# FP4 unpacking split between VectorE and ScalarE and started in the setup, FFN statistics taken in the attention turns, and a new order of the turns

## The chip, the cores and the metric

The kernel runs on one core of a Trainium2 chip. The metric is the device time of one execution in microseconds. Engines are named as in the profile: PE is TensorE's matmul, PEld its weight load, DVE VectorE, ACT ScalarE, POOL GpSimd, SP SyncE, which here issues DMAs only. A PSUM bank is called `bank0` to `bank7` (6 and 7 as one tile, `bank67`).

## What is computed

One pre-norm decoder layer over x of 16 batches of 128 tokens by 512 features, all float32:

```python
x = x + _L0_attn_ref(_layernorm(x, axis=-1), L0_attn_Wqkv_w, L0_attn_Wqkv_b)
x = x + _L0_xattn_ref(_layernorm(x, axis=-1), ctx_512, ctx_512)
x = x + _L0_ffn_ref(_layernorm(x, axis=-1), L0_ffn_gate_up_packed, L0_ffn_gate_up_scales, L0_ffn_down_packed, L0_ffn_down_scales)
```

The first line is causal self-attention with 16 heads of 32 and rotary embedding. The second is attention of 32 query heads of 16 over 8 key/value heads taken straight from the context. The third is a gated FFN (512 to 1408 and back) whose output is divided by its root mean square. The FFN's weights are FP4: eight 4-bit codes in an int32 word, one float16 scale for each group of 128 inputs.

```python
nib = w[:, :, None] >> shifts & jnp.uint32(15)
vals = _FP4_LUT[nib.astype(jnp.int32)].reshape(out_f, in_p * 8)
s_full = jnp.repeat(s, group_size, axis=1)
return vals * s_full
```

## The kernel before

Everything stays in SBUF between one load and one store. There are three blocks, one behind the other; engines run their own instruction lists and wait for each other by counting semaphores (`Steps`), so the order written out for each engine is the order in which it works.

**Setup.** Constants, scales, words and the QKV weights are loaded by SP. PE transposes the scales and then the twelve 128x512 blocks of the QKV weights (L227); ACT writes each block's high half (`w_high`, L236) and DVE its low half (`w_low`, L250), so that a float32 product is made from three float16 matmuls.

**Attention turns.** Turn t, of 19 (0 to 18), works on four batches at once: projections and rotary of batch t, self-attention of a = t-1, the norm and queries of cross-attention of c = t-2, and cross-attention proper of d = t-3. Turns 0 to 3 and 15 to 18 are written out; turns 4 to 14 are a hardware loop, one code for eleven turns. `pe_turn`, `dve_turn`, `act_turn`, `pool_turn` and `sp_turn` hold the order of each engine. A step that several lines of the prediction speak of is the row of maxima: DVE takes four maxima of the self-attention scores (`self_max`, L695), PE transposes them (L530), ACT copies them to `max_rows` (L908), SP moves them by DMA into `q_stack` (L1012), and only then can PE compute the transposed scores (`self_scores_t`, L393 and L395). Cross-attention does the same with `xneg_max` (`cross_max` L703, `cross_scores` L416, transposed at L453, DMA L1008, `cross_scores_t` L423, exponentials L860, sums L429, output copy L904, transposes L539, then DVE's `inv2` and `att2` at L797 and L801). The first transposes of a turn are those of `xneg_max` (or of `z1`, L458, in turns 0 to 2); the times of turns below go from one such transpose to the next.

**FP4 unpacking.** The FFN's eleven tiles of 128 hidden features come in six batches of two (the last of one), in turns `BATCH_TURNS` = 0, 1, 2, 15, 16, 17. A batch is four code steps on DVE (`unpack(k)`: magnitude L721, sign L722, code L726), each a shift and mask of the words, put at four places of the turn; eight row instructions on DVE (`down_rows`, L735, codes times scale, 128x128 each); PE transposes of codes (L446) and rows (L438); and ACT copies of both into `v_gu` and `w_down`. SP loads the next batch's words once the last sign step is done.

**FFN input.** In turns 16, 17 and 18 the normalisation of batches 0 to 7 for the FFN is done as well (`extra_z`: three, three and two): `dve_stats` (bn_stats L616, aggregate, variance), a power on POOL, `dve_scale` (L628), transposes (L643), and high and low halves (ACT L649, DVE L654). Batches 8 to 15 are done inside the FFN block.

**FFN.** Four groups of four batches, eleven tiles each: gate and up matmuls (L1195, L1196), scaled sums on DVE and ACT, silu, product on POOL, and the down matmuls of the group before.

## Time and profile before

| | us |
|---|---|
| runs of the kernel before | 824.02, 825.15, 821.91 (median 824.02) |
| profiled execution, its own time | 824.46 |
| its span in the profile | 822.7 |
| PE busy | 725.4 (88%) |
| DVE busy | 620.2 (75%) |
| ACT busy | 433.9 (53%) |
| POOL busy | 317.7 (39%) |

The span goes from the first to the last instruction of the profiled execution; its own time is 1.8 us longer. Busy shares are means over stages with different limits, so they are read by stage: setup 0 to 26.3 us, turns 0 to 18 up to 502.3 us, FFN from there to the end. In a row of the timeline the first number is the start and the second the duration, both in us; brackets give the engine's idle time ahead of the instruction and what ended it. Successive instructions of one engine overlap a little in these rows, so the pace of a series is the difference of starts. A row by stretch gives start and end, the length, then busy us and instruction count of PE, PEld, DVE, ACT and POOL in turn, then TensorE's granted clock as a share of full speed, the DMA share and GB/s.

### The profile page before, as it was taken

How to read it: one execution, taken by the hardware profiler on the slowest of the kernel's cores; microseconds unless marked ns; L12 is line 12 of the kernel's file. 1: busy time of each engine (PE TensorE's matmuls, PEld its weight loads, DVE VectorE, ACT ScalarE, POOL GpSimd, SP SyncE). 2: the span in 40 equal slices, each digit the busy share in tenths (PEclk: the TensorE clock that was granted, in tenths of full speed). 3: DMA queues.
4: the chain of work that ended last, by engine and by line, in shares of the span. 5: the costliest groups of instructions: out<-in, count | busy, mean ns of one | idle time of the engine just before them, and what ended most of it. 6: DMA issues, size and time to landing. Idle time of an engine off the chain costs nothing. (4 is left out here: it accounts for less than half of the span.)

```text
span 822.7 us, 16810 instructions
## 1 busy us (share of the span) xinstructions
PE 725.4 (88%) x5774; PEld 413.0 (50%) x5774; DVE 620.2 (75%) x1021; ACT 433.9 (53%) x683; POOL 317.7 (39%) x345
## 2 busy tenths in 40 slices
PE   4577999999999999999877538889999899999997
PEld 3244655555555555555445213224454445455576
DVE  4798887778887778887897755999866886677641
ACT  3144756666656666656565434774445344544521
POOL 0233342444443444443341213994333433344321
PEclk9799999999999999999998658999999899999999
DMA  8600000000000000000000000000000100010011
GB/s 283 200 11 1 12 3 2 1 1 0 1 1 0 1 1 0 1 1 0 5 8 7 0 0 2 1 0 2 1 1 1 52 0 1 1 51 2 1 65 38
DMA packets 17337, 15.54 MB, mean 19 GB/s; under 512 B 10751, under 2 KB 11018, under 8 KB 17294
## 3 DMA queue, kind: packets, MB, share of 16 engines
q1 hardware_dynamic: 17294, 14.98, 5.7%
q8 instruction: 25, 0.41, 0.2%
q14 instruction: 18, 0.15, 0.1%
HBM read 10.59 MB, written 4.19 MB: 18 GB/s over the span
## 5 line engine op out<-in xcount | busy, mean ns | idle before, releaser
L1195 PE MATMUL bank<-w_high,v_gu 128*128 128x512 f16 x352 | 139.0, 395 | 17.7 <-DVE gate L1245 7.5
L1245 DVE SCALAR_TENSOR_TENSOR gate<-bank,s_gu,gate 128x512 f32<-128x512 f32 x132 | 97.8, 742 | 54.9 <-PE bank L1196 51.7
L1196 PE MATMUL bank<-w_low,v_gu 128*128 128x512 f16 x352 | 137.3, 390 | 0.0
L703 DVE TENSOR_REDUCE xneg_max<-bank 128x8 f32<-128x1024 f32 x64 | 78.3, 1223 | 13.2 <-PE bank L416 12.5
L1345 POOL TENSOR_TENSOR up_last<-up,up_last 128x512 f32<-128x512 f32 x44 | 56.4, 1281 | 79.6 <-ACT up_last L1280 70.8
L1195 PEld LDWEIGHTS bank<-w_high,v_gu 128*128 128x128 f16 x352 | 34.7, 98 | 98.8 <-issue 29.2
L860 ACT ACTIVATE xprob<-bank 128x1024 f32<-128x1024 f32 x64 | 65.6, 1025 | 33.3 <-PE bank L423 33.3
L1335 POOL TENSOR_TENSOR h<-gate,up_last 128x512 f32<-128x512 f32 x44 | 60.4, 1372 | 45.5 <-ACT gate L1285 44.7
L1280 ACT ACTIVATE up_last<-bank,s_gu 128x512 f32<-128x512 f32 x44 | 30.3, 688 | 89.3 <-PE bank L1196 89.3
L371 PE MATMUL bank<-w_high,z_high 128*128 128x512 f16 x192 | 74.1, 386 | 1.5 <-DVE z_low L744 1.5
L373 PE MATMUL bank<-w_high,z_low 128*128 128x512 f16 x192 | 73.7, 384 | 0.0
L372 PE MATMUL bank<-w_low,z_high 128*128 128x512 f16 x192 | 73.6, 383 | 0.0
L1160 PE MATMUL bank<-wd_high,h_high 128*128 128x512 f32 x132 | 72.7, 551 | 0.0
L659 POOL TENSOR_TENSOR rstd<-var,neg_half 128x1 f32<-128x1 f32 x40 | 23.5, 587 | 118.4 <-DVE var L621 118.4
L960 POOL TENSOR_TENSOR by_sin<-qk,cst 128x256 f32<-128x256 f32 x64 | 46.0, 739 | 58.9 <-DVE qk L671 58.7
L1245 DVE SCALAR_TENSOR_TENSOR up<-bank,s_gu,up 128x512 f32<-128x512 f32 x88 | 65.1, 739 | 0.4 <-PE bank L1196 0.2
L695 DVE TENSOR_REDUCE neg_max<-bank 128x4 f32<-128x512 f32 x64 | 42.4, 686 | 23.7 <-PE bank L387 23.7
L855 ACT ACTIVATE prob<-bank 128x512 f32<-128x512 f32 x64 | 36.4, 597 | 41.2 <-PE bank L395 41.2
L1280 ACT ACTIVATE gate<-bank,s_gu 128x512 f32<-128x512 f32 x44 | 30.3, 688 | 45.2 <-PE bank L1196 37.7
L1221 DVE TENSOR_TENSOR h_low<-h,h_high 128x512 fp32r<-128x512 f32 (+1 forms) x44 | 51.6, 1174 | 1.9 <-ACT h_high L1275 1.8
L1162 PE MATMUL bank<-wd_high,h_low 128*128 128x512 f32 x132 | 52.8, 400 | 0.0
L1161 PE MATMUL bank<-wd_low,h_high 128*128 128x512 f32 x132 | 52.3, 396 | 0.0
(145 smaller groups left out, 1604.9 us busy)
## 6 DMA issues: line engine op xcount, KB each, us to landing
out<-ctx_all SPq DMA_DIRECT2D x16, 256.0 KB, 2.1
x_all<-in_x SPq DMA_DIRECT2D x1, 3584.0 KB, 20.8
...
bias<-in_L_attn_Wqkv_b SPq DMA_DIRECT2D x1, 768.0 KB, 12.5
...
xq_stack<-xmax_rows SPq DMA_DIRECT2D x32, 4.0 KB, 1.8
...
```

The source lines that it names most:

```text
L371: nc.tensor.matmul(bank[:], z1_high[:, k, :], w_high[:, k, cols], start=(k == 0), stop=False)
L372: nc.tensor.matmul(bank[:], z1_high[:, k, :], w_low[:, k, cols], start=False, stop=False)
L373: last = nc.tensor.matmul(bank[:], z1_low[:, k, :], w_high[:, k, cols], start=False, stop=(k == KD - 1))
L703: nc.vector.tensor_reduce(xneg_max[:].rearrange("p (u h) -> p u h", u=2)[:, :, XG * j:XG * (j + 1)], x01[:].rearrange("p (u g k) -> p u g ...
L860: nc.scalar.activation(xprob[:, j::4].rearrange("p u g q -> p u (g q)"), x01[:].rearrange("p (u n) -> p u n", u=2), ACT.Exp).then_inc(a4_a ...
L1160: nc.tensor.matmul(banks[b_y + c][:], h_high[:, i, tokens], wd_high[:, i, :], start=(i == 0), stop=False)
L1195: nc.tensor.matmul(unit_bank(n, m)[:], values, z_high[:, n % 2, g, :], start=True, stop=False)
L1196: nc.tensor.matmul(unit_bank(n, m)[:], values, z_low[:, n % 2, g, :], start=False, stop=True).then_inc(t_pe.sem, 1)
L1245: nc.vector.scalar_tensor_tensor(acc[:, slot, :], unit_bank(n, m)[:], s_gu[:, w * IT:(w + 1) * IT, :][:, it, g:g + 1], acc[:, slot, :], AL ...
L1280: nc.scalar.activation(acc, unit_bank(n, m)[:], ACT.Copy, scale=s_gu[:, (m % 2) * IT:(m % 2 + 1) * IT, :][:, it, m // 2:m // 2 + 1]).then_ ...
L1335: nc.gpsimd.tensor_tensor(h[:, slot, :], gate[:, slot, :], up_last[:, slot, :], ALU.mult).then_inc(h_pool.sem, 1)
L1345: nc.gpsimd.tensor_tensor(up_last[:, slot, :], up[:, slot, :], up_last[:, slot, :], ALU.add).then_inc(t_pool.sem, 1)
```

## The change

- The first batch of FP4 words is unpacked in the setup. ACT issues its word DMAs ahead of its other work; DVE runs the four code steps before it copies the scales; PE transposes codes and rows, and ACT makes the rows and copies four tiles, all before the QKV weights. SP loads the second batch's words once the first batch's last sign step is done, ahead of the large loads of x and context.
- The other batches move to turns 0, 1, 2, 3 and 15 (the one of a single tile). Turns 16 and 17 have none.
- `down_rows` is an ACT activation with the scale (with the FP4 unit folded into `s_dn`) in place of a DVE instruction. The four code steps stand in one block, `codes`, between the second self-attention maximum and the query's bias.
- The statistics of the FFN normalisation are split: bn_stats for batch t-4 runs in turn t into `stf` (batch 15's in the third tile of the first FFN group), and `dve_mean` needs only the aggregate and the variance.
- The row of ones in `k_stack` is written by ACT in place of DVE's memset.
- Steps of the turn stand in a new order on PE, DVE, ACT and POOL, in the loop too: among others PE's self scores ahead of the second projection step, the transpose of the maxima behind one more projection step, keys behind the cross output, the last projection step ahead of the output transposes; on DVE the key's bias and first cross maximum ahead of the next batch's scaling.

```diff
--- before.py
+++ after.py
...
+        def codes(dve, i, magnitude, sign, steps):
...
+            for k in range(4):
+                if k:
+                    dve.wait_ge(*steps.after(i, f"code{k - 1}"))
+                left = 9 - 4 * k
+                shift = ALU.logical_shift_left if left >= 0 else ALU.logical_shift_right
+                nc.vector.tensor_scalar(magnitude[:, 0:n], half_words, abs(left), 0x0E00, shift, ALU.bitwise_and).then_inc(steps.sem, 1)
+                nc.vector.tensor_scalar(sign[:, 0:n], half_words, 12 - 4 * k, 0x8000, ALU.logical_shift_left, ALU.bitwise_and).then_inc(steps.sem, 1)
+                dve.wait_ge(*steps.after(i, f"sign{k}"))
+                nc.vector.tensor_tensor(planes[:, :, k, :], magnitude[:, 0:n].rearrange("p w (n l) -> p (w n) l", l=P // 4),
+                                        sign[:, 0:n].rearrange("p w (n l) -> p (w n) l", l=P // 4), ALU.bitwise_or).then_inc(steps.sem, 1)
+
+        def down_rows(rows, w, tile):
+
+            for n in range(KD):
+                last = nc.scalar.activation(rows[:, w, n, :].rearrange("p (l k) -> p k l", k=4), code[:, w, 2 * KD + n].bitcast(F16),
+                                            ACT.Copy, scale=s_dn[:, tile, n:n + 1])
+            return last
...
@@ -197,12 +234,13 @@
...
-                load_words(sp, 0)
...
                 sp.dma_start(bias[:], bqkv.partition_broadcast(P)).then_inc(loaded["bias"], 16)
+                sp.wait_ge(*w_dve.after(0, "sign3"))
+                load_words(sp, 1)
                 sp.dma_start(x_all[:, X_FIRST:, :], x[X_FIRST:].rearrange("b p d -> p b d")).then_inc(loaded["x"], 16)
                 sp.dma_start(ctx_all[:], ctx_in.rearrange("b p d -> p b d")).then_inc(loaded["ctx"], 16)
...
+                pe.wait_ge(*w_dve.after(0, "code3"))
+                for w in range(2):
+                    for n in range(2 * KD):
+                        last = nc.tensor.transpose(banks16[2 + w][:, n * P:(n + 1) * P],
+                                                   code[:, w, n].rearrange("p k l -> p (k l)").bitcast(F16), ident16)
+                    last.then_inc(w_pe.sem, 1)
+                pe.wait_ge(*w_dve.after(0, "s_dn"))
+                for w in range(2):
+                    pe.wait_ge(*w_act.after(0, f"rows{w}"))
+                    for n in range(KD):
+                        last = nc.tensor.transpose(banks[w][:, n * P:(n + 1) * P], rows0[:, w, n, :], ident)
+                    last.then_inc(w_pe.sem, 1)
...
+                load_words(act, 0)
+                act.wait_ge(*w_dve.after(0, "s_dn"))
+                for w in range(2):
+                    down_rows(rows0, w, w).then_inc(w_act.sem, 1)
+                for w in range(2):
+                    act.wait_ge(*w_pe.after(0, f"gu{w}"))
+                    nc.scalar.mul(v_gu[:, w].rearrange("p w g o -> p (w g o)"), banks16[2 + w], FP4_UNIT).then_inc(w_act.sem, 1)
+                for w in range(2):
+                    act.wait_ge(*w_pe.after(0, f"down{w}"))
+                    nc.scalar.copy(w_down[:, w, :], banks[w][:]).then_inc(w_act.sem, 1)
...
+                dve.wait_ge(loaded["words"], i_words(0))
+                codes(dve, 0, magnitude0, sign0, w_dve)
...
-        BATCH_TURNS = (0, 1, 2, NB - 1, NB, NB + 1)
+        BATCH_TURNS = (-1, 0, 1, 2, 3, NB - 1)
...
+                pe.wait_ge(*u_act[w].after(i, "rows"))
...
+            project(1, q1, (1,))
             if exists(a):
                 pe.wait_ge(*a2_dve.after(a, "m3"))
                 pe.wait_ge(*(a3_act.after(c, "qs1") if exists(c) else a2_act.after(a, "ks1")))
                 nc.tensor.transpose(t0[0:NH, 0:P], neg_max[:], ident).then_inc(a2_pe.sem, 1)
-            project(1, q1, (1,))
...
+            project(2, q0, (0,))
+            if has_tile(t, 0):
+                down_transposes(0)
...
+            if isinstance(t, int) and t == FIRST - 1 and batch(t) is not None:
+                pe.wait_ge(*unpacked(t, "gu"))
...
+        def dve_mean(dve, b, mv, var):
+
+            dve.wait_ge(*f_dve.after(b, "stats"))
+            dve.wait_ge(*n_dve.after(b - 1, "z"))
+            dve.nop(nofuse=True)
+            nc.vector.bn_aggr(mv[:], stf[:, b, :]).then_inc(n_dve.sem, 1)
+            dve.wait_ge(*n_dve.after(b, "mean_var"))
+            nc.vector.tensor_scalar_add(var[:], mv[:, 1:2], LN_EPS).then_inc(n_dve.sem, 1)
...
-                dve_stats(dve, e, n_dve, st1, mv1, var1)
+                dve_mean(dve, e, mv1, var1)
...
-            if batch(t) is not None:
-                unpack(0)
...
+            if zs[0] is not None:
+                next_z1(zs[0])
...
-            if batch(t) is not None:
-                unpack(1)
...
+            if zs[0] is not None:
+                dve_low(dve, zs[0], q0)
...
-            if zs[0] is not None:
-                next_z1(zs[0])
             if batch(t) is not None:
-                unpack(2)
+                dve.wait_ge(loaded["words"], i_words(batch(t)))
+                dve.wait_ge(*u1_pe.after(batch(t) - 1, "gu"))
+                dve.wait_ge(*u1_act.after(batch(t) - 1, "rows"))
+                codes(dve, batch(t), magnitude, sign, u_dve)
             if exists(t):
...
+            if zs[1] is not None:
+                next_z1(zs[1])
...
-            if batch(t) is not None:
-                unpack(3)
...
+            if exists(t - 4):
+                dve.wait_ge(*a4_pool.after(t - 4, "x"))
+                nc.vector.bn_stats(stf[:, t - 4, :], x_all[:, t - 4, :]).then_inc(f_dve.sem, 1)
...
+            if zs[2] is not None:
+                next_z1(zs[2])
+            if exists(t):
+                rotated("q")
...
-            if has_tile(t, 0):
-                down_rows(0)
+            if exists(t):
...
+            if has_tile(t, 0):
+                act.wait_ge(*u_dve.after(batch(t), "code3"))
+                act.wait_ge(*u0_pe.after(batch(t) - 1, "down"))
+                down_rows(dn_rows, 0, first_tile(batch(t)) + 0).then_inc(u0_act.sem, 1)
...
+            if exists(d):
+                pool.wait_ge(*a4_dve.after(d, "att"))
+                nc.gpsimd.tensor_tensor(x_all[:, d, :], x_all[:, d, :], att2[:].rearrange("p u j g d -> p (u j g d)"), ALU.add).then_inc(a4_pool.sem, 1)
...
-            if exists(d):
-                pool.wait_ge(*a4_dve.after(d, "att"))
-                nc.gpsimd.tensor_tensor(x_all[:, d, :], x_all[:, d, :], att2[:].rearrange("p u j g d -> p (u j g d)"), ALU.add).then_inc(a4_pool.sem, 1)
...
-                nc.vector.memset(k_stack[3 * HD:3 * HD + 1, :, :], 1.0).then_inc(pads_zeroed, 1)
...
+                nc.scalar.activation(k_stack[3 * HD:3 * HD + 1, :, :], bc(ident[3 * HD:3 * HD + 1, :], 1, NH),
+                                     ACT.Copy, bias=1.0, scale=0.0).then_inc(pads_zeroed, 1)
...
-                    dve_stats(dve, b, n_dve, fst, fmv, fvar)
+                    dve_mean(dve, b, fmv, fvar)
...
+                if isinstance(it, int) and it == 2 and n == 0:
+                    nc.vector.bn_stats(stf[:, NB - 1, :], x_all[:, NB - 1, :]).then_inc(f_dve.sem, 1)
...
```

The PE's list in the setup, before (the scales' transposes, then the QKV weights):

```order
L214 MATMUL bank0<-cst16,gu_srows 128x4 x22
L218 MATMUL bank1<-cst16,dn_srows 128x12 x4
L227 MATMUL bank4<-cst,raw_w 128x128 x4
L227 MATMUL bank5<-cst,raw_w 128x128 x4
L227 MATMUL bank67<-cst,raw_w 128x128 x8
```

and now, at the same place:

```order
L252 MATMUL bank0<-cst16,gu_srows 128x4 x22
L256 MATMUL bank1<-cst16,dn_srows 128x12 x4
L261 MATMUL bank2<-cst16,code 128x128 x8
L261 MATMUL bank3<-cst16,code 128x128 x8
L268 MATMUL bank0<-cst,rows0 128x128 x4
L268 MATMUL bank1<-cst,rows0 128x128 x4
L277 MATMUL bank4<-cst,raw_w 128x128 x4
```

Two sets of eight code transposes and two of four row transposes now stand between the scales and the QKV weights.

DVE's list in turn 3, before, from the cross-attention norm to the query's cosines (`neg_max` are the maxima, `qk` the bias):

```order
L761 TENSOR_SCALAR z2<-x_all,mv2,rstd2 128x2x16x16
L695 TENSOR_REDUCE neg_max<-bank4 128x4
L695 TENSOR_REDUCE neg_max<-bank5 128x4
L671 SCALAR_TENSOR_TENSOR qk<-bank2,bias 128x512
L695 TENSOR_REDUCE neg_max<-bank4 128x4
L695 TENSOR_REDUCE neg_max<-bank5 128x4
L780 COPY xq_stack<-bank1 128x1024
L677 TENSOR_TENSOR rot<-qk,cst 128x512
```

and now, from the last of four code steps on:

```order
L211 TENSOR_SCALAR magnitude<-words 128x768
L212 TENSOR_SCALAR sign<-words 128x768
L214 TENSOR_TENSOR code<-magnitude,sign 128x24x32
L748 SCALAR_TENSOR_TENSOR qk<-bank2,bias 128x512
L772 TENSOR_REDUCE neg_max<-bank4 128x4
L772 TENSOR_REDUCE neg_max<-bank5 128x4
L830 COPY xq_stack<-bank1 128x1024
L754 TENSOR_TENSOR rot<-qk,cst 128x512
L683 BN_STATS st1<-x_all 128x6
```

The turn had no code steps; twelve code instructions now stand between its second maximum and its query bias. In the turns from 4 on, bn_stats into `stf` stands between the last two of these rows.

DVE's list in turn 16, before, from the low half of the first FFN input (`w_low` holds it) to the second cross maximum:

```order
L654 TENSOR_TENSOR w_low<-bank2,w_high 128x4x128
L616 BN_STATS st1<-x_all 128x6
L619 BN_AGGR mv1<-st1 128x2
L621 TENSOR_SCALAR var1<-mv1 128x1
L628 TENSOR_SCALAR z1<-x_all,mv1,rstd1 128x512
L797 RECIPROCAL inv2<-bank67 128x4x4 x2
L801 TENSOR_TENSOR att2<-bank67,inv2 128x256 x2
L735 TENSOR_SCALAR dn_rows<-code,s_dn 128x4x32 x4
L703 TENSOR_REDUCE xneg_max<-bank67 128x2x4
L735 TENSOR_SCALAR dn_rows<-code,s_dn 128x4x32 x4
L703 TENSOR_REDUCE xneg_max<-bank67 128x2x4
```

and now, from the low half of the second input on:

```order
L731 TENSOR_TENSOR w_low<-bank2,w_high 128x4x128
L837 BN_STATS stf<-x_all 128x6
L695 BN_AGGR mv1<-stf 128x2
L697 TENSOR_SCALAR var1<-mv1 128x1
L704 TENSOR_SCALAR z1<-x_all,mv1,rstd1 128x512
L851 RECIPROCAL inv2<-bank67 128x4x4 x2
L855 TENSOR_TENSOR att2<-bank67,inv2 128x256 x2
L780 TENSOR_REDUCE xneg_max<-bank67 128x2x4 x4
L877 RECIPROCAL inv1<-bank0 128x16
```

The rows between the cross maxima have left this list, and the bn_stats that stands in it is batch 12's, for later, no longer that of the input that is scaled next.

## Rows read from the trace of the kernel before

**Rows 1.** By stretch: turns 0 with 1, then 2, 3, 7, 15 to 18.

```profile
26.30:66.60 40.30, 31.94 (x271) 18.45 (x272) 33.89 (x71) 16.31 (x23) 10.65 (x13) 0.93 0.20 53
66.60:94.40 27.80, 21.95 (x260) 14.08 (x259) 26.68 (x49) 13.92 (x22) 10.32 (x12) 1.00 0.05 9
94.40:119.10 24.70, 24.32 (x269) 14.14 (x268) 19.72 (x34) 15.63 (x23) 9.37 (x13) 1.00 0.01 2
193.50:218.10 24.60, 24.28 (x267) 14.08 (x267) 19.61 (x33) 15.64 (x23) 10.40 (x14) 1.00 0.00 1
390.60:421.50 30.90, 27.70 (x293) 16.31 (x292) 27.51 (x50) 18.80 (x27) 10.90 (x13) 0.94 0.05 8
421.50:453.80 32.30, 22.52 (x265) 15.16 (x264) 27.53 (x57) 17.47 (x27) 8.18 (x10) 0.84 0.03 5
453.80:483.40 29.60, 14.45 (x110) 7.94 (x110) 22.69 (x46) 11.07 (x16) 8.54 (x11) 0.64 0.00 0
483.40:502.30 18.90, 8.50 (x42) 3.21 (x42) 6.46 (x15) 7.01 (x9) 2.36 (x3) 0.66 0.01 1
```

**Rows 2.** Timeline of PE, setup and turn 0: start, duration, instructions, idle.

```profile
10.53 5.79 PE L227 MATMUL bank<-cst,raw_w 128*128 128x128 f32 x32 [5.35 <-DMA raw_w<-in_L_attn_Wqkv_w]
...
26.30 1.12 PE L458 MATMUL bank<-cst,z 128*128 128x128 f32 x4 [7.43 <-DVE k_stack L1040]
...
35.97 0.62 PE L446 MATMUL bank<-cst,code 128*128 128x128 f16 x8 [0.91 <-DVE code L726]
```

**Rows 3.** Timeline of SP's DMA issues, then of DVE, setup.

```profile
4.41 1.61 SPq L202 DMA_DIRECT2D raw_w<-in_L_attn_Wqkv_w  x3
...
14.87 5.68 DVE L250 SCALAR_TENSOR_TENSOR w_low<-bank,w_high 128x512 f16<-128x512 f32 x9 [0.16 <-ACT w_high L236]
...
24.47 1.76 DVE L1040 MEMSET k_stack<- 1x2048 f16 x1 [0.48 <-issue]
```

**Rows 4.** Timeline of DVE, two code steps of turn 0.

```profile
28.73 0.35 DVE L721 TENSOR_SCALAR magnitude<-words 128x768 uint16<-128x768 uint16 x1
29.00 0.35 DVE L722 TENSOR_SCALAR sign<-words 128x768 uint16<-128x768 uint16 x1
...
29.98 0.36 DVE L721 TENSOR_SCALAR magnitude<-words 128x768 uint16<-128x768 uint16 x1
```

**Rows 5.** Timeline of POOL, DVE and PE, start of turn 15.

```profile
392.89 1.38 POOL L1000 TENSOR_TENSOR x_all<-x_all,att 128x512 f32 x1
...
393.07 1.41 DVE L722 TENSOR_SCALAR sign<-words 128x768 uint16<-128x768 uint16 x1
...
395.93 0.62 PE L379 MATMUL bank<-cst,k 128*96 128x128 f16 x8 [3.07 <-DVE z_low L744]
```

**Rows 6.** Timeline of ACT, turn 2: two 128x128 casts.

```profile
67.74 0.50 ACT L877 CAST xk<-ctx_all 128x128 f16<-128x128 f32 x2
```

**Rows 7.** Timeline of PE and DVE, turn 7; DMA issues, median to landing.

```profile
205.99 0.28 PE L530 MATMUL bank<-cst,neg_max 128*16 128x128 f32 x1
...
208.32 0.37 DVE L797 RECIPROCAL inv<-bank 128x16 f32<-128x16 f32 x2 [0.84 <-PE bank L539]
...
q_stack<-max_rows SPq DMA_DIRECT2D x16, 4.0 KB, 1.7
```

**Rows 8.** DVE by line, turns 16, 17: count, busy us, mean ns, idle before.

```profile
L703 DVE TENSOR_REDUCE xneg_max<-bank 128x8 f32<-128x1024 f32 x8 | 9.8, 1220 | 0.9 <-PE bank L416 0.9
L616 DVE BATCH_NORM_STATS2 st<-x_all 128x6 f32<-128x512 f32 x8 | 5.5, 682 | 0.0
...
L722 DVE TENSOR_SCALAR sign<-words 128x768 uint16<-128x768 uint16 (+1 forms) x8 | 4.5, 566 | 0.0
L721 DVE TENSOR_SCALAR magnitude<-words 128x768 uint16<-128x768 uint16 (+1 forms) x8 | 3.8, 474 | 0.0
L726 DVE TENSOR_TENSOR code<-magnitude,sign 128x768 uint16<-128x768 uint16 (+1 forms) x8 | 3.7, 467 | 0.4
L735 DVE TENSOR_SCALAR dn_rows<-code,s_dn 128x128 f32<-128x128 f16 x12 | 2.8, 337 | 0.0
```

More of the change, by code:

```diff
@@ L97, with __init__ @@
     AHEAD = 3
-    def __init__(self, sem, names, ahead=AHEAD, unit=1):
+    def __init__(self, sem, names, ahead=AHEAD, unit=1, first=0):
         self.sem = sem
@@ L109, in after @@
     def after(self, b, name):
-        count = (b + self.ahead) * len(self.names) + self.names.index(name) + 1
+        count = (b - self.first + self.ahead) * len(self.names) + self.names.index(name) + 1
         return self.sem, count * self.unit
@@ L344, in unpacked @@
         def unpacked(t, part):
-            return u_act.after(batch(t), f"{part}{tiles_of(batch(t)) - 1}")
+            return u_act[tiles_of(batch(t)) - 1].after(batch(t), part)
         def t0_free(t):
@@ L495, in pe_turn @@
             project(0, q0, (3,), "q")
+            if exists(t):
+                pe.wait_ge(*a1_dve.after(t, "low"))
+                pe.wait_ge(*last_user((a2_dve, t - 2, "att"), (a1_dve, t - 1, "bk")))
+            project(1, q1, (0,))
             if exists(a):
@@ L540, in pe_turn @@
                 last.then_inc(a4_pe.sem, 1)
[L541 to L546 removed]
+            if exists(c):
+                pe.wait_ge(*a3_pool.after(c, "lk"))
+                pe.wait_ge(*a3_dve.after(c, "qs0"))
+                cross_keys(t1_16)
             if exists(t):
@@ L600, in pe_turn @@
                 cross_scores(3)
+            project(2, q0, (3,), "v")
             if exists(a):
+                pe.wait_ge(*a2_act.after(a, "den"))
+                nc.tensor.transpose(t0[:, 0:P], den_t[:], ident).then_inc(a2_pe.sem, 1)
                 pe.wait_ge(*a2_act.after(a, "o"))
@@ L925, in act_turn @@
                 self_exp(1)
+            if zs[2] is not None:
+                act_high(act, zs[2], q0)
             if has_tile(t, 0):
-                act.wait_ge(*u_pe.after(batch(t), "down0"))
-                nc.scalar.copy(w_down[:, 2 * batch(t) + 0, :], t0[:]).then_inc(u_act.sem, 1)
+                act.wait_ge(*u0_pe.after(batch(t), "gu"))
+                nc.scalar.mul(v_gu[:, first_tile(batch(t)) + 0].rearrange("p w g o -> p (w g o)"), t1_16, FP4_UNIT).then_inc(u0_act.sem, 1)
             if exists(a):
@@ L1027, in _ @@
             def _(pe):
-                for steps in (a1_pe, a2_pe, a3_pe, a4_pe, u_pe, n_pe):
+                for steps in (a1_pe, a2_pe, a3_pe, a4_pe, u0_pe, u1_pe, n_pe):
                     steps.start(pe)
@@ L1034, in _ @@
             def _(dve):
[L1035 removed]
+                for steps in (ln_dve, a1_dve, a2_dve, a3_dve, a4_dve, u_dve, f_dve, n_dve, l_dve):
                     steps.start(dve)
```

235 lines of the change are left out of this document (102 added, 133 removed).

## The prediction

> **What bounds the kernel now.** I read the stages first, then the waits at their edges. A loop turn (turn 3 and the eleven behind it look alike) lasts 24.6 us, PE is busy 24.28 of them at a granted clock of 1.00, and DVE has 5 us to spare: there PE's own matmuls are the bound [rows 1]. In turns 0 to 2 and 15 to 17 it is otherwise. Turn 2 lasts 27.8 us with DVE busy 26.68; turns 15, 16 and 17 last 30.9, 32.3 and 29.6 us with DVE at 27.51, 27.53 and 22.69, while PE waits and its granted clock falls to 0.94, 0.84 and 0.64 [rows 1]. These are the turns with an FP4 batch. In turns 16 and 17 the unpacking alone holds DVE for 4.5 + 3.8 + 3.7 + 2.8 = 14.8 us, and eight bn_stats for another 5.5 [rows 8]. Turn 18 has no batch; no engine is busy even half of its 18.9 us, so it is one serial chain: row of maxima by DMA, four exponentials, sums, attention output [rows 1]. Ahead of it all stands the setup: PE starts turn 0 at 26.30, and its last 7.43 us of waiting end with a memset of k_stack on DVE, 1.76 us long, that is queued ahead of PE's start [rows 2, 3].
>
> **Prices.** One of the four code steps of a two-tile batch (magnitude, sign, code) takes 29.98 - 28.73 = 1.25 us on DVE, so a batch takes 5.0 [rows 4]. Beside a POOL tensor operation the 0.35 us sign step took 1.41 [rows 4, 5]. The eight row instructions take 337 ns each [rows 8], 2.7 us a batch. On ACT no trace row shows them. The nearest are two 128x128 casts in 0.50 us [rows 6], 0.25 each, so 2.0 a batch; between 0.2 and 0.3 each, the sum below moves by less than 0.5. A set of eight half transposes takes PE 0.62 [rows 2].
>
> **Setup: +0.7 us (0 to +3).** SP loses four word DMAs, so the QKV weights are issued about 2 us before their 4.41 and should land near 8.5 instead of 10.5 [rows 2, 3]. PE no longer starts on them. ACT issues the words first thing, I take them as there at 5 us, codes are done at 10.0, PE's two sets of half transposes at 11.8 (at the slower pace that its transposes show in the setup), ACT's eight rows at 12.4 and PE's eight row transposes at 13.3 (0.72 per four, from 5.79 us for 32 [rows 2]). ACT then copies four tiles (some 3 us) before its first w_high, at 15.3 and so 3.6 us later than now. The present wait for the third weight block goes, so DVE's last w_low ends 3.0 us later than its 14.87 + 5.68 = 20.55 [rows 3]. But the memset has gone to ACT, which is idle then (some 2 us, hidden behind the first normalisation; uncovered it would cost up to 2). Normalisation ended at 24.0 before the memset, now at 27.0, against 26.30 [rows 2, 3]. Behind SP's new wait stand the second batch's words, x and ctx; their first readers come in turns 0 to 2, over 15 us after the wait ends, so nothing.
>
> The Trainium skill ("DMA: Bandwidth & Descriptors", section on issuing engines not being separate DMA queues) says that DMAs issued from different engines run on the same 16 DMA engines and interleave, which saves issue time alone. By that the words would share the way with the weights and could land a microsecond later, and the setup would cost +1.7; no row of this trace shows ACT issuing a DMA.
>
> **Turns 0 to 3: -1.0 us (-5 to +4).** Turns 0 and 1: DVE loses 5.4 us of rows, but the 5.0 us of codes now stand in one block ahead of the query bias, and in turn 1 ahead of the third and fourth maximum, for which the transposed scores, exponentials and sums of the turn wait. Walking both turns by their order I get -2.2. Turn 2: DVE has 26.68 - 2.7 = 24.0 us of work, and PE waits once for the fourth maximum behind the codes; 26.4 instead of 27.8, -1.4. Turn 3 gains a batch it did not have: 5.0 us of codes plus about 1 for POOL's part beside them, of which DVE's idle time takes up some 3.5; PE gets two tiles' transposes (four sets, 1.9 us with their overlap) and a 1.2 us wait for the fourth maximum: 27.3 instead of 24.7, +2.6. ACT's rows stand ahead of xo_t there and end before PE asks for it. PE's new wait at the end of turn 3 is for a copy that ACT has done by then: nothing, about 1 if not.
>
> **Loop, turns 4 to 14: 0 (-3 to +4).** The same matmuls stand in another order. The bn_stats added (0.68 us [rows 8]) falls into a place where DVE waits 0.84 us for PE [rows 7]. The row of maxima is transposed 0.65 us later in the turn than now: PE did it at 205.99, 12.5 us into the turn [rows 7]. Now it comes at 13.1, ACT's copy ends at 13.8 behind xo_t, the row lands 1.7 us after issue [rows 7], at 15.5, and PE asks for it at 16.4: 0.9 us of cover. The four cross maxima follow closer on each other than now, and end at about 24.5, as PE does.
>
> **Turns 15 to 18: -16.6 us (-11 to -20).** Turn 15 has one tile instead of two, behind the first maxima and no longer ahead of z_low, for which PE now waits 3.07 us [rows 5]. I take PE's 24.6 plus one tile's transposes (1.0) and 0.2: 25.8, -5.1. Turns 16 and 17 lose their 14.8 us of unpacking [rows 8] and all but the aggregate of six statistics (six bn_stats go, two come). What is late then is the cross attention chain: turn 18's 18.9 us plus four maxima at 1.22 [rows 8] and 0.5 of scores each is 25.8, and it overlaps a little with the next turn; 24 is the low end. I take 25.0 and 25.3: -7.3 and -4.3. Turn 18 has one statistic less beside its chain: 0.
>
> **FFN: +0.5 (-0.7 to +0.7).** One bn_stats (0.68 [rows 8]) joins DVE in the first group; eight leave later groups, where I count nothing.
>
> Sum: 0.7 - 1.0 + 0 - 16.6 + 0.5 = -16.4. The profiled execution took 824.46 us, so 808.1; the median of the runs is 0.44 lower, which changes nothing at this precision: **808 us**.
>
> **Rivals.** (a) The chain in turns 16 and 17 is slower than turn 18 says, since PE's steps in it run at a granted clock of 0.64 to 0.84 and the FFN's z work stands between them; then 28 and 27 us, the drain gives 11: 813. For it: the clocks in rows 1. Against: with 15 us less on DVE the waits that lowered it shrink. (b) The loop gets shorter, since the turn's last steps no longer end in a projection behind which PE waits for the last cross maximum; 0.3 us a turn, 804. (c) Setup and early turns lose: the code block stalls the maxima for its full 5.0 in turns 1 to 3, +6: 814. The Trainium skill ("SBUF — State Buffer", section on the two separate sides) says DVE in a two-port mode and GpSimd shut each other out for whole instructions; by it each POOL operation beside the block would cost DVE its whole length, which points this way. Rows 5 show 1.06 us lost for one. (d) The unpacking was not the limit: DVE's freed time turns into waiting for the chain and only turn 15's 3.07 us and little else return, 821. Against: DVE is busy 27.53 of 32.3. (e) Slower: in every loop turn the first transposed scores wait for the row of maxima. It costs from 0.9 us of delay on, 11 to 13 times per microsecond; to eat 16.4 and 4 more it needs 1.7 beyond the cover, a row landing 4.3 us after issue: 829. Rows 7 show a median of 1.7.
>
> **How the numbers follow.** Forecast 0.62, (a) 0.16, (b) 0.08, (c) 0.05, (d) 0.05, (e) 0.04. A measurement of this kernel can tell about 0.5%, 4.1 us, from no change: faster (below 820) 0.91, within 0.05, slower 0.04. The range goes from 800 (drain -20, loop -3, turns 0 to 3 as forecast) to 817 (drain -11 with 4 lost before it); it leaves out (d) and (e).
>
> **What would show it.** Turn 0's first transposes near 27.0, with w_high starting near 15. Turns 0 to 3 near 14, 24, 26.4 and 27.3. Loop turns at 24.6 with the same PE busy time; a PE wait on the q_stack DMA there would mean (e). Turns 15 to 17 at 25 to 26 each, PE waiting there for exponentials and cross maxima, no longer for z_low; turn 18 unchanged; the FFN at 320 to 321. The forecast is wrong if turns 16 and 17 stay near 30, or if the loop turn moves by over 0.4 us.

## The result, and the profile after the change

The changed kernel takes **815.08 us**, median of 5 runs (813.61 to 817.82), against 824.02 for the kernel before (821.91 to 826.05): a ratio of 0.9905, with an interval of 0.9885 to 0.9925. It is faster by 9 us, inside the range of 800 to 817, but 7 us short of the forecast 808, so only a little over half of the forecast gain came. The profiled execution is the slowest of the five, 817.82 us with a span of 816.0; a second profile of the same kernel, taken below, has 814.62 and 812.8.

The stages of the two kernels, in us, cut at the first transposes of each turn (own table, from the timelines of PE; "again" is the second profile, f1 the experiment that comes out best):

| stage | before | forecast | after | again | f1 |
|---|---|---|---|---|---|
| setup | 26.3 | 27.0 | 32.3 | 31.8 | 28.2 |
| turns 0 and 1 | 40.3 | 38.1 | 42.6 | 41.2 | 38.1 |
| turn 2 | 27.8 | 26.4 | 28.9 | 28.3 | 26.3 |
| turn 3 | 24.7 | 27.3 | 27.3 | 27.2 | 27.2 |
| turns 4 to 14 | 271.6 | 271.6 | 271.2 | 271.2 | 271.3 |
| turn 15 | 30.9 | 25.8 | 25.6 | 25.6 | 25.6 |
| turn 16 | 32.3 | 25.0 | 25.3 | 25.1 | 26.4 |
| turn 17 | 29.6 | 25.3 | 25.7 | 25.4 | 24.4 |
| turn 18 | 18.9 | 18.9 | 18.4 | 18.4 | 20.0 |
| FFN | 320.4 | 320.9 | 318.7 | 318.7 | 319.6 |

From turn 3 to turn 18 everything came within half a microsecond. The gap lies in the setup and in turns 0 to 2. The answer to [rows 1], the stretches of the kernel after: turns 0 with 1, 2, 3, one loop turn, and 15 to 18. The columns are the length, the busy time of PE, PE's weight loads, DVE, ACT and POOL with their instructions, PE's granted clock (1.00 is 2.4 GHz, 0.50 is 1.2), the DMA share and GB/s.

```profile
32.30:74.90 42.60, 34.66 (x270) 20.15 (x271) 28.34 (x54) 21.29 (x39) 12.48 (x13) 0.83 0.07 11
74.90:103.80 28.90, 24.06 (x259) 15.72 (x258) 23.48 (x41) 16.52 (x30) 9.87 (x12) 0.88 0.05 8
103.80:131.10 27.30, 25.98 (x293) 16.20 (x292) 24.96 (x46) 21.38 (x35) 11.31 (x14) 1.00 0.03 6
205.40:230.00 24.60, 24.12 (x267) 14.43 (x268) 20.15 (x35) 16.00 (x23) 11.20 (x14) 1.00 0.00 1
402.30:427.90 25.60, 25.14 (x280) 15.30 (x280) 22.34 (x43) 18.44 (x29) 10.15 (x13) 1.00 0.01 2
427.90:453.20 25.30, 19.29 (x239) 12.84 (x239) 18.00 (x35) 14.73 (x23) 7.37 (x10) 0.93 0.01 2
453.20:479.00 25.80, 12.90 (x98) 6.84 (x98) 14.60 (x29) 9.71 (x14) 6.43 (x9) 0.70 0.01 1
479.00:497.30 18.30, 8.66 (x41) 3.37 (x41) 5.58 (x14) 6.48 (x8) 2.60 (x4) 0.68 0.00 0
```

Turns 15 to 17 are the forecast gain: DVE, at 27.51, 27.53 and 22.69 before, is busy 22.34, 18.00 and 14.60. But turn 2 now has a granted clock of 0.88 where it had 1.00, and with DVE 3 us less busy it is longer than before.

The setup, where [rows 2, 3] stood: the issues on ACT and SP, then DVE, ACT and PE.

```profile
0.72 0.48 ACTq L226 DMA_DIRECT2D words<-in_L_ffn_gate_up_packed  x1
...
2.39 1.50 SPq L238 DMA_DIRECT2D raw_w<-in_L_attn_Wqkv_w  x3
...
10.27 0.36 DVE L211 TENSOR_SCALAR magnitude<-words 128x768 uint16<-128x768 uint16 x1 [9.16 <-DMA words<-in_L_ffn_down_packed]
...
21.40 7.27 DVE L313 SCALAR_TENSOR_TENSOR w_low<-bank,w_high 128x512 f16<-128x512 f32 x12 [5.83 <-ACT w_high L296]
...
29.44 1.91 ACT L1102 ACTIVATE k_stack<-cst 1x2048 f16<-1x2048 f32 x1 [1.81 <-PEq L229]
...
15.32 1.89 PE L261 MATMUL bank<-cst,code 128*128 128x128 f16 x16 [9.54 <-DVE code L214]
...
32.30 1.09 PE L523 MATMUL bank<-cst,z 128*128 128x128 f32 x4 [5.31 <-DVE z L704]
```

ACT issues the first words DMA at 0.72 and the last at 2.31, ahead of SP's weights at 2.39. Yet DVE waits 9.16 us for them and starts its codes at 10.27. Behind that, PE, which transposes the batch ahead of the weights, stands idle for 9.54 us to 15.32, and DVE's first w_low has to wait until ACT has copied the batch's tiles (to 20.88) and made the first w_high: it comes at 21.40, where it was 12.31 before. The memset, now on ACT, ends at 31.35 beside the normalisation and costs nothing. Of the DMA issues of the first 30 us (size, median us from issue to landing), the smaller half of the words from either engine shows where the time went:

```profile
words<-in_L_ffn_down_packed ACTq DMA_DIRECT2D x2, 32.0 KB, 5.5
words<-in_L_ffn_down_packed SPq DMA_DIRECT2D x2, 32.0 KB, 2.9
```

Pieces of the same size take 5.5 us beside the weights and 2.9 from SP later, behind loads that have drained by then. The slowest of the four on ACT took 7.9. The packets on ACT's queue (q10: packets, MB, share of the 16 DMA engines), between 2.3 and 4.5 us and then from 4.5 to 10 us, say why:

```profile
q10 hardware_dynamic: 964, 0.14, 37.9%
...
q10 hardware_dynamic: 636, 0.06, 8.6%
```

In the first 2.2 us ACT's queue moves 964 of the words' 1600 packets. In the 5.5 us behind them, when SP's weights flow on the same DMA engines (880 packets, 1.76 MB), it moves the other 636. So the queue is not slow by itself; it shares the way.

Turn 1, DVE and then PE, and turn 2's wait of the same kind:

```profile
55.14 0.35 DVE L211 TENSOR_SCALAR magnitude<-words 128x768 uint16<-128x768 uint16 x1
...
60.65 1.28 DVE L772 TENSOR_REDUCE neg_max<-bank 128x4 f32<-128x512 f32 x2
...
61.98 0.38 PE L599 MATMUL bank<-cst,neg_max 128*16 128x128 f32 x1 [3.51 <-DVE neg_max L772]
62.16 0.64 PE L436 MATMUL bank<-w_high,z_high 128*128 128x512 f16 x1
...
69.14 0.38 PE L437 MATMUL bank<-w_low,z_high 128*128 128x512 f16 x1
...
89.01 0.38 PE L599 MATMUL bank<-cst,neg_max 128*16 128x128 f32 x1 [4.69 <-DVE neg_max L772]
```

The code block of four steps lasts from 55.14 to 60.13, between the second and the third maximum. PE, which has the transpose of all four maxima in its queue, waits 3.51 us for the fourth, and 4.69 us in turn 2. What follows is the second loss: a projection matmul starts every 0.43 us behind the wait and every 0.216 us at 69.14. The granted clock of the stretches behind the two waits, with one of normal pace between:

```profile
61.90:67.50 5.60, 5.52 (x21) 2.99 (x22) 2.84 (x7) 3.09 (x7) 1.34 (x3) 0.50 0.23 36
67.50:74.90 7.40, 7.40 (x114) 5.35 (x113) 3.45 (x5) 6.14 (x10) 3.09 (x3) 1.00 0.01 2
89.00:94.50 5.50, 5.49 (x20) 2.98 (x21) 2.71 (x6) 3.37 (x8) 1.19 (x2) 0.50 0.25 40
```

PE is busy 5.5 us at half its clock after each of the two waits. Ahead of the change no wait in turns 1 and 2 was longer than 2.24 us, and the clock was 1.00 in both.

### The profile page after: what moved, and what is told of

Read it like the earlier page. It is cut to its first block and busy times, and to the rows that moved or that the text cites. A ratio compares the mean times of both kernels' runs of the same rounds, so it can differ in the third digit from the quotient of the medians.

```text
span 816.0 us, 16829 instructions
## 1 busy us (share of the span) xinstructions
PE 724.6 (89%) x5774; PEld 418.4 (51%) x5774; DVE 596.4 (73%) x976; ACT 453.2 (56%) x728; POOL 325.9 (40%) x345
## 5 line engine op out<-in xcount | busy, mean ns | idle before, releaser
L1250 PE MATMUL bank<-w_high,v_gu 128*128 128x512 f16 x352 | 138.4, 393 | 17.3 <-DVE gate L1300 6.9
L906 ACT ACTIVATE xprob<-bank 128x1024 f32<-128x1024 f32 x64 | 65.6, 1025 | 25.9 <-PE bank L488 25.1
L436 PE MATMUL bank<-w_high,z_high 128*128 128x512 f16 x192 | 76.2, 397 | 1.5 <-DVE z_low L791 1.5
L437 PE MATMUL bank<-w_low,z_high 128*128 128x512 f16 x192 | 75.3, 392 | 0.0
L736 POOL TENSOR_TENSOR rstd<-var,neg_half 128x1 f32<-128x1 f32 x40 | 28.8, 721 | 87.3 <-DVE var L688 66.1
L1014 POOL TENSOR_TENSOR by_sin<-qk,cst 128x256 f32<-128x256 f32 x64 | 50.1, 804 | 30.0 <-DVE qk L748 30.0
L901 ACT ACTIVATE prob<-bank 128x512 f32<-128x512 f32 x64 | 38.0, 598 | 18.6 <-PE bank L460 18.3
```

The source lines that it names most:

```text
L436: nc.tensor.matmul(bank[:], z1_high[:, k, :], w_high[:, k, cols], start=(k == 0), stop=False)
L437: nc.tensor.matmul(bank[:], z1_high[:, k, :], w_low[:, k, cols], start=False, stop=False)
L906: nc.scalar.activation(xprob[:, j::4].rearrange("p u g q -> p u (g q)"), x01[:].rearrange("p (u n) -> p u n", u=2), ACT.Exp).then_inc(a4_a ...
L1250: nc.tensor.matmul(unit_bank(n, m)[:], values, z_high[:, n % 2, g, :], start=True, stop=False)
```

## The experiments

**e1: words ahead of the weights.**

```diff
 # SP, setup
                 sp.dma_start(dn_srows[0:DG, :], down_scales)...
+                load_words(sp, 0)
                 for part, name in enumerate(("wq", "wk", "wv")):
 # ACT, setup
-                load_words(act, 0)
```

> The changed kernel, but the four DMAs of the setup's FP4 words are issued by SP ahead of the QKV weights again, as before the change, and no longer by ACT. Theory (the setup lost 5.3 us more than predicted because the words, 192 KB in small pieces, landed at 10.2 us among the weights instead of at 5): they land near 6.5, the code steps run from 6.6 to 11.6, and everything behind them in the setup moves up by as much: turn 0's first transposes at 28.7 instead of 32.30, the weights 2 us later but still there when PE asks for them; 811.5 us, 3.5 less than the changed kernel's 815.1. Rival (the price is the work itself, or the weights become what is late): turn 0 starts at 31 or later, 814 to 816.

Measured: 812.55 us (809.78 to 815.96), 0.9866 of the kernel before (0.9840 to 0.9892); 0.9905 without this edit. DVE and PE of its profile, then turn 1:

```profile
6.51 0.36 DVE L211 TENSOR_SCALAR magnitude<-words 128x768 uint16<-128x768 uint16 x1 [5.40 <-DMA words<-in_L_ffn_down_packed]
...
17.64 7.27 DVE L313 SCALAR_TENSOR_TENSOR w_low<-bank,w_high 128x512 f16<-128x512 f32 x12 [5.83 <-ACT w_high L296]
...
28.55 1.09 PE L523 MATMUL bank<-cst,z 128*128 128x128 f32 x4 [5.31 <-DVE z L704]
...
57.94 0.28 PE L599 MATMUL bank<-cst,neg_max 128*16 128x128 f32 x1 [3.51 <-DVE neg_max L772]
...
43.30:68.20 24.90, 18.60 (x207) 12.28 (x206) 16.89 (x33) 14.66 (x26) 7.35 (x8) 1.00 0.06 10
```

The codes start at 6.51 and turn 0 at 28.55, as the theory had it to 0.2 us. 3.75 us of the setup's price was when the words arrive. In every profile with the words on ACT's queue turn 0 starts at 31.8 to 32.5, with them on SP's ahead of the weights (e1, e3, f1, g2) at 28.1 to 28.6. The edit changes queue and order at once; that ACT's queue is not slow by itself, the packets above show. DVE still waits for its first w_high until 17.64. Turn 1 holds a surprise: PE's wait is again 3.51 us, but the clock stayed at 1.00, and the turn took 24.9 us instead of 27.6.

**e2: the code steps apart.** Each of the four steps has a place of its own again.

```diff
 # DVE, a turn
                 q_copy(0, s0_16)
+            step(0)
...
                 q_copy(1, t1_16)
+            step(1)
...
                 self_max(1)
-                codes(dve, batch(t), magnitude, sign, u_dve)
+            step(2)
...
                 self_max(3)
+            step(3)
```

> The changed kernel, but the four code steps of a batch stand apart on DVE again (one after the first q_stack copy, one after the second, one after the second maximum, one after the fourth) and not in one block ahead of the query bias. Theory (the block makes PE wait 3.5, 4.7 and 1.0 us for the fourth maximum in turns 1, 2 and 3, and after the two long waits PE runs at half pace for some 5 us): the three waits go, the granted clock of turns 1 and 2 is 1.00 instead of 0.88, turns 1 to 3 take 23.5, 26 and 26 us instead of 27.6, 28.9 and 27.3: 807 us, 8 less than the changed kernel. Rival (turns 0 to 3 are longer by the new order or by the rows on ACT, not by the block): turns 1 to 3 stay within 2 us in all, 813 to 817.

Measured: 814.40 us (814.11 to 817.34), ratio 0.9892 (0.9871 to 0.9912). The long waits went and turns 1 and 2 fell to 24.6 and 26.3 us, turn 1 short of the theory's 23.5 and 1.00, but the total hardly moved:

```profile
48.90:73.50 24.60, 20.49 (x208) 13.16 (x206) 16.57 (x33) 14.24 (x26) 7.36 (x8) 0.93 0.06 10
73.50:99.80 26.30, 22.00 (x258) 14.09 (x259) 23.32 (x41) 15.99 (x30) 10.43 (x12) 1.00 0.06 9
...
44.23 0.66 PE L503 MATMUL bank<-cst,dn_rows 128*128 128x128 f32 x4 [1.69 <-ACT dn_rows L220]
...
PE bank L604 <- ACT xo_t L963: 1.7, 1, 1.7
```

The first two rows are turns 1 and 2, with a granted clock of 0.93 and 1.00; in turn 1 it fell once, behind a wait of 2.64 us for POOL. The others are what was paid: in turn 0 PE waits 1.69 us for ACT's rows, since the last step now comes behind the query bias, and in turn 3 it waits 1.7 us for xo_t, which stands behind those rows on ACT. Turns 0, 3 and 15 grew by 1.8, 1.2 and 0.6 us. The block is the wrong order in two turns and the right one in three.

**e3: both.**

> The edits of e1 and e2 together. Theory: they lie in different stages and add up: 815.1 - 3.5 - 8 = 803.5 us. Rival (turn 0's start is not what sets the end of the early turns, or one edit undoes the other): no more than the better of the two alone.

Measured: 812.31 us (811.38 to 813.82), ratio 0.9861 (0.9840 to 0.9883). The setup is that of e1 (28.1), turns 1 and 2 those of e2 (24.3 and 26.4), turns 3 and 15 as long as in e2, turn 0 at 15.8 us where e1 has 14.7 and e2 16.8. The edits add up in their stages, but what e2 loses elsewhere is lost here too.

**e4: no batch in the setup.**

```diff
-        BATCH_TURNS = (-1, 0, 1, 2, 3, NB - 1)
+        BATCH_TURNS = (0, 1, 2, 3, NB - 1, NB)
```

(and the words, codes, transposes, rows and copies of batch 0 taken out of the setup)

> The changed kernel, but no batch in the setup: the six batches stand in turns 0, 1, 2, 3, 15 and 16, two tiles in turn 15 and the last one in turn 16. It tells what the batch in the setup costs and gives. Theory: the setup loses its words, transposes, rows and copies, and the memset that now runs on ACT is hidden, so turn 0 starts at 24.5 (26.30 before the change, less the memset's 1.8), 7.8 less than the 32.30 of the changed kernel; turn 15 has one tile more (1 to 2 us), turn 16 a batch of one (some 3 us, its cross chain partly covers it); turns 0 to 3 as in the changed kernel: 815.1 - 7.8 + 4.5 = 812. Rival (the drain's gain hangs on the batch in the setup): turns 15 and 16 go back to about 30 each, 817 or more.

Measured: 818.50 us (816.01 to 820.65), ratio 0.9927 (0.9906 to 0.9949). Turn 0 starts at 24.0. Turns 15 and 16, and a new wait of PE:

```profile
393.70:421.60 27.90, 26.03 (x292) 16.19 (x292) 23.76 (x43) 21.41 (x35) 10.39 (x13) 1.00 0.03 6
421.60:452.30 30.70, 22.28 (x251) 14.17 (x251) 21.90 (x47) 17.32 (x29) 7.40 (x10) 0.83 0.01 2
...
PE bank L695 <- DVE z L679: 2.6, 1, 2.6
```

So the batch in the setup costs 8.3 us as it was built, and returns 2.3 and 5.4 in turns 15 and 16 (27.9 and 30.7 us here). Turn 18 is longer too, 20.2 us, but f1 below, with the batch in the setup, has 20.0 there, so this is not shown to be the batch. I had given the single tile in turn 16 a price of 3; it holds DVE ahead of the FFN's first z, for which PE waits 2.6 us. By the medians the batch in the setup is a net gain of 3.4 us as built; the two intervals overlap, so that it is a gain at all is likely and not shown. With e1's order of DMAs it costs 4.5.

**f1: words ahead, steps apart in turns 1 and 2 alone.**

```diff
+                apart = isinstance(t, int) and t in (1, 2)
```

> The words ahead of the weights (as in e1), and the code steps apart in turns 1 and 2 alone; turns 0, 3 and 15 keep the block. With the steps apart everywhere, turns 1 and 2 fell to 24.6 and 26.3 us as the theory has it, but turns 0, 3 and 15 rose by 1.8, 1.2 and 0.6. Theory (the block costs where maxima stand behind it and PE has too little other work, and is the better order where it doesn't): setup 28.5, turns 0 to 3 at 14.8, 24.4, 26.4 and 27.2, turn 15 at 25.6: 809 to 810 us, the fastest so far. Rival (what the steps apart gave in turns 1 and 2 was chance of the clock): as e1, 812.5.

Measured: **807.33 us** (807.05 to 810.46), ratio 0.9802 (0.9783 to 0.9822), with e1's edit included. Turns 1, 2, 16 and 18:

```profile
42.60:66.30 23.70, 19.05 (x208) 12.28 (x207) 16.57 (x34) 14.30 (x26) 7.39 (x8) 1.00 0.06 10
66.30:92.60 26.30, 22.02 (x259) 14.10 (x259) 23.35 (x41) 15.97 (x29) 10.47 (x12) 1.00 0.06 9
...
416.70:443.10 26.40, 20.80 (x239) 13.46 (x239) 17.98 (x35) 14.73 (x23) 7.38 (x10) 0.87 0.01 2
467.50:487.50 20.00, 9.66 (x41) 3.52 (x42) 5.62 (x14) 6.48 (x8) 2.60 (x4) 0.59 0.01 1
```

Turns 0 to 3 are at 14.4, 23.6, 26.3 and 27.2, where the prediction had 14, 24, 26.4 and 27.3. The last two rows show the spread that remains: in this execution turn 16 ran at a clock of 0.87 and took 26.4 us, where the changed kernel had 25.3 at 0.93, and turn 18 took 20.0 at 0.59, where it had 18.3 at 0.68.

**f2: PE kept busy through the two waits.** The block stays where it is.

```diff
+            for _ in range({1: 15, 2: 20}.get(t, 0) if isinstance(t, int) else 0):
+                nc.tensor.matmul(x0[:], z1_high[:, 0, :], w_high[:, 0, 0:D], start=True, stop=True)
             if exists(a):
                 pe.wait_ge(*a2_dve.after(a, "m3"))
```

> The changed kernel with 15 matmuls more on PE in turn 1 and 20 in turn 2, just ahead of the transpose that waits 3.5 and 4.7 us for the fourth maximum (their result goes to a bank that nothing reads; 0.216 us each, 3.2 and 4.3 us). PE is busy instead of idle there and the code block stays where it is. Theory (the wait costs twice: once itself, and once by the half pace in which PE runs on for some 5 us behind it): waits of 0.3 us or so remain, the turns keep their dependencies, but the granted clock of both is 1.00 instead of 0.88, and they take 24.9 and 26.2 us instead of 27.6 and 28.9: 811 us, 4 less than the changed kernel. Rival (the half pace comes from something else, or the wait alone is the cost): no change or up to 1 us slower, 815 to 816.

Measured: 814.30 us (812.46 to 816.07), ratio 0.9878 (0.9859 to 0.9897). The remaining waits, turns 1 and 2, and a wait in turn 4:

```profile
61.60 0.28 PE L601 MATMUL bank<-cst,neg_max 128*16 128x128 f32 x1 [0.27 <-DVE neg_max L774]
...
85.96 0.28 PE L601 MATMUL bank<-cst,neg_max 128*16 128x128 f32 x1 [0.37 <-DVE neg_max L774]
...
46.90:71.90 25.00, 21.93 (x223) 13.83 (x221) 16.96 (x33) 14.77 (x26) 7.42 (x8) 1.00 0.06 10
71.90:98.00 26.10, 25.55 (x279) 16.34 (x279) 23.52 (x41) 16.25 (x29) 10.18 (x12) 1.00 0.05 9
...
129.42 0.39 PE L488 MATMUL bank<-xq_stack,xk_stack 64*128 64x512 f16 x2 [1.19 <-DMA xq_stack<-xmax_rows]
```

Both turns came as the theory has them: clock 1.00, 24.9 and 26.1 us, with PE doing useless work and the maxima as late as before. Turn 2 shows what the half pace costs: unfilled, its wait of 4.7 us took the clock down in all five profiles (the first, f4, e1, e4, f3), and the turn took 28.3 to 28.9 us. So 2.2 to 2.8 us were the half pace, and the wait itself was within what the prediction had (26.4). In turn 1 e1 reached the same 24.9 us with nothing filled, so there f2 alone can't tell the filling from chance; its 24.9 at full pace is still 0.9 above the 24 of the prediction, which is the wait. The total fell by less than a microsecond, for the profile shows turn 4 at 27.3 us instead of 25.0 (the cross-attention's row of maxima landed after 2.9 us, the longest of its 32, and PE waited 1.19 us for it, 1.02 for a cross maximum and 0.56 for self-attention's row), and turns 16 and 18 longer by 1.1 and 0.9. The last two are not the filling: f1, which fills nothing, has turn 16 at 26.4 us with the same granted clock of 0.87, and turn 18 at 20.0 with the same 0.59. Whether the edit causes the late rows in turn 4 stays open.

**f3: statistics back in the FFN's normalisation.**

```diff
-                nc.vector.bn_stats(stf[:, t - 4, :], x_all[:, t - 4, :])...   # in each turn
+            nc.vector.bn_stats(stf[:, b, :], x_all[:, b, :])...               # ahead of the mean
```

> The changed kernel with the statistics of the FFN normalisation taken where its mean is again: no bn_stats for it in turns 4 to 18 ahead of time, but 3, 3 and 2 in turns 16 to 18 and 8 in the first FFN groups. It tells what this part of the change is worth. Theory (DVE has 5 us to spare in a loop turn, and in turns 16 to 18 the chain of the cross attention is late, not DVE, so it is worth little there; the FFN, 1.8 us shorter after the change, gives 1 to 2 back): loop unchanged, turns 16 to 18 +0 to +1 each, FFN +1 to +2: 816 to 818 us. Rival (the FFN's 1.8 us were chance of the clock): FFN as after the change, 815.

Measured: 819.90 us (818.17 to 823.78), ratio 0.9952 (0.9936 to 0.9968): 4.8 us slower than with this part of the change, more than either theory said. Turns 16 and 17 take 26.8 and 26.2 us (+1.5 and +0.5), the FFN 320.2 (+1.6), the loop 271.5 (+0.3); in the other stages this profile is at most 0.3 slower. Of turn 16 most is the clock: it ran at 0.87 here as in f1, which has the statistics early and took 26.4, so some 0.4 us is left for them. These stages don't add up to 4.8; where the rest of the medians' difference lies, the one profile doesn't show. The FFN's gain is no chance: in the ten profiles with the statistics taken early it lasts 318.0 to 319.6 us, in the two without 320.2 and 320.3.

**f4: the changed kernel once more.**

> The changed kernel once more, for a second profile of it: e1 has the same wait of 3.51 us in turn 1 as the changed kernel, yet there turn 1 took 24.9 us at a granted clock of 1.00, not 27.6 at 0.88. Theory (whether the clock falls at a wait of this length is chance, and this is the spread of 813.6 to 817.8 us between its runs): turn 1 at either 24.9 or 27.6 us, turn 2 at 28.9 or 26, all else within 0.5 us a stage. Rival (the spread lies elsewhere, in the setup's DMAs or the drain): turns 1 and 2 as before, another stage differs by over 1 us.

Measured: 814.62 us. Its stages stand in the table above. Turn 1 took 26.1 us, which is neither of the two values expected. PE there:

```profile
51.00 1.91 PE L444 MATMUL bank<-cst,k 128*96 128x128 f16 x16 [2.65 <-POOL k L1010]
...
62.66 0.28 PE L599 MATMUL bank<-cst,neg_max 128*16 128x128 f32 x1 [3.50 <-DVE neg_max L772]
```

This time the clock fell behind the shorter wait, of 2.65 us (sixteen transposes in 1.91 us, 1.07 in the other profile), and not behind that of 3.50. Of the 3.2 us between the two spans, 1.5 lie in turn 1, 0.6 in turn 2, 0.5 in the setup and 0.6 in turns 16 to 18. The same waits cost a different amount from run to run.

**g1: the weights ahead of the batch's copies**, on top of f1.

```diff
 # ACT, setup: rows, then
-   v_gu copies (2), w_down copies (2), w_high (12)
+   w_high (12), v_gu copies (2)
 # DVE, setup: w_low (12), then
+   w_down copies (2)
```

(the edit as an order of steps; on PE the first four weight blocks also go ahead of the rows' transposes)

> f1 (words ahead, steps apart in turns 1 and 2) with the rest of the setup's price attacked: ACT makes the twelve w_high right behind the eight rows and copies v_gu only after them, the two w_down copies go to the end of DVE's queue, and PE transposes the first four weight tiles ahead of the rows. Theory (in f1 DVE still waits 5.8 us for the first w_high, since ACT copies four tiles of the batch ahead of it; 14.4 us is when ACT's rows end): first w_high near 14.5 instead of 17.0, last w_low near 22.5 and its two copies to 23.7 instead of 24.9, turn 0 at 27.0 instead of 28.2: 806 us, 1.2 less than f1. Rival (ACT and DVE only swap which of them ends the setup): turn 0 at 28 or later, 807.5.

Measured: 807.43 us (805.91 to 808.27), ratio 0.9802 (0.9780 to 0.9825), the same as f1. The setup got its microsecond:

```profile
11.39 2.57 ACT L220 ACTIVATE rows<-code,s_dn 128x128 f32<-128x128 f16 x8 [9.38 <-DVE s_dn L305]
13.88 0.60 ACT L291 ACTIVATE w_high<-bank 128x512 f16<-128x512 f32 x1
...
27.24 1.08 PE L524 MATMUL bank<-cst,z 128*128 128x128 f32 x4 [6.51 <-DVE z L705]
```

w_high starts at 13.88, the copies end at 23.6 and turn 0 starts at 27.24 instead of 28.21. Turn 0 gives 0.6 of it back, and the rest is below what the runs can tell.

**g2: PE kept busy ahead of turn 0**, on top of f1.

```diff
+                for _ in range(6):
+                    nc.tensor.matmul(x0[:], w_high[:, 0, 0:P], w_high[:, 0, 0:D], start=True, stop=True)
                 pe.wait_ge(pads_zeroed, 4)
```

(and three more behind turn 0's first transposes)

> f1 with six matmuls more on PE between the setup and turn 0's first transposes and three between these and the first projection (0.43 us each at half pace, into a bank that nothing reads), where PE waits 5.3 and 1.5 us. Theory (the filling that took turns 1 and 2 to a granted clock of 1.00 does so in turn 0 too, where it is 0.77, but PE is not the bound there: DVE's code block stands ahead of the query bias, and turn 1's second k transposes wait 2.64 us for POOL behind that chain): turn 0's projections run 2 us earlier, but turns 0 and 1 together stay within 0.7 us of the 38.0 of f1: 807 us. Rival (the half pace of turn 0 is on the path): turns 0 and 1 together 36 us or less, 805 us.

Measured: 807.87 us (806.22 to 810.96), ratio 0.9813 (0.9789 to 0.9837). PE, and DVE behind its code block:

```profile
28.19 0.63 PE L523 MATMUL bank<-cst,z 128*128 128x128 f32 x4 [0.81 <-issue]
...
46.28 1.06 PE L444 MATMUL bank<-cst,k 128*96 128x128 f16 x16 [2.65 <-POOL k L1020]
...
35.11 0.68 DVE L750 SCALAR_TENSOR_TENSOR qk<-bank,bias 128x512 f32<-128x512 f32 x1
```

Turn 0's transposes run in 0.63 us instead of 1.09, the projections follow at full pace, and turns 0 and 1 together take 37.6 us instead of 38.1. The query bias starts at 35.11, as soon as DVE's block is over, and turn 1's k transposes still wait 2.65 us for POOL. Full pace was worth 0.5 us of 38 here, and nothing in the total, since PE is not what is late.

## Why the prediction came out short

**Setup: +0.7 forecast, +6.0 and +5.5 measured; the range ended at +3.** The step that failed is "ACT issues the words first thing, I take them as there at 5 us". They were complete at 10.2. The walk behind it was right: the codes took 5.0 us, and every later step came in its order, 5.1 to 6.0 us late (ACT's rows took 0.32 us each, above the 0.2 to 0.3 allowed). e1 moved the words ahead of the weights and got 3.75 us of it back; the remaining 1.5 is that even there, issued from 2.39 us on, they are complete at 6.5 and not at 5. The prediction cited the Trainium skill ("DMA: Bandwidth & Descriptors", section on issuing engines not being separate DMA queues) against its own sum and priced it at one microsecond. The traces agree with the rule (636 packets in 5.5 us beside the weights, 964 in 2.2 us ahead of them), and the price was five times that: first issued on another engine did not mean first landed.

**Turns 0 to 2: -3.6 forecast, +3.4 and +1.4 measured.** Here "turn 2 ... PE waits once for the fourth maximum behind the codes; 26.4" and its like for turn 1 named the right wait. The step that failed is that nothing was put down for what the wait does to PE afterwards, 5.5 us at half clock. f2 shows this apart for turn 2: with the wait filled and the block in place it takes 26.1. In turn 1 the wait was also under-priced, by 0.9 us (24.9 at full pace for 24), and turn 0 took 15.0 for 14. With turn 3 the four turns lost 6.0 and 3.9 us, against a range of -5 to +4. The profile before had shown the sign in turns 15 to 18, where the clock was 0.94 to 0.64 beside PE's waits [rows 1], but I used it only as an argument in a rival. The Trainium skill ("TensorE: Matmul & The Clock Gate", section "Part 1: The HAM clock gate") says that the array's clock falls to half after idle time and that the number of matmuls at the slow pace varies from run to run of one kernel; e1, f4 and the first profile, with the same waits in turn 1 and 24.9, 26.1 and 27.6 us, agree.

Rival (c), setup and early turns lose 6 us for 814, had the place and nearly the time, at a chance of 0.05. The time is in part luck, since the setup's loss came from the words, which (c) doesn't name. Its mechanism was half right: the block does stall the maxima. What it took from the Trainium skill ("SBUF — State Buffer", section on the two separate sides) shows in turns 2 and 3, where a sign step took 1.32 us beside a POOL operation of the same length and a magnitude step 1.20 beside one of 1.18; the block took 6.05 and 6.06 us there. In turn 1 no POOL operation fell beside it, and it took 4.99, as priced.

**Turn 3 and the loop** came as forecast: 27.3 for 27.3, and 24.6 a loop turn with no wait for the row of maxima, against rivals (b) and (e). Only f2's turn 4 shows what (e) would have been: one late row of self-attention's maxima, 0.56 us of waiting.

**Turns 15 to 18: -16.6 forecast, -16.7 and -17.3 measured.** The unpacking was the limit there (rival (d) falls), and turn 18's serial chain is what takes its place. PE's waits in turns 16 to 18 (total, count, longest):

```profile
PE bank L488 <- ACT xprob L906: 6.6, 6, 1.5
PE bank L488 <- DMA xq_stack<-xmax_rows: 6.5, 3, 3.0
PE bank L481 <- DVE xneg_max L780: 5.2, 5, 1.4
```

Exponentials, rows of maxima and cross maxima; the wait for z_low of [rows 5] is 0.2 now. Rival (a)'s slower chain did not show. e4 and f3 take parts of the drain's gain out: 7.7 us in turns 15 and 16 hang on the batch in the setup, some 1 of the 2.0 in turns 16 and 17 on the statistics, the rest of it being the clock. The gain that is left, with turn 17's batch now in turn 3, rows on ACT and a new order of the steps, was not taken apart.

**FFN: +0.5 forecast (-0.7 to +0.7), -1.7 measured.** The step that failed is "Eight leave later groups, where I count nothing": what leaves weighs more than the one that joins, and f3 gives 1.6 of it back.

**The sum.** 5.3 us in the setup, 7.0 in turns 0 to 2, -2.2 in the FFN and -0.4 elsewhere lead from the 808.1 of the forecast to the 817.8 of the first profile. With the two causes taken out (f1) the kernel takes 807.3, with every early stage but the setup at its forecast. That this total meets 808 is in part luck: in f1's profile the setup and turns 16 and 18 are 1.2, 1.4 and 1.1 us over, turn 17 and the FFN 0.9 and 1.3 under.
